# Second layer's blocks: GpSimd copies the second slots' rows, and pooling's small products are laid out anew

## The edit

`send_rows` copies each batch's pooled rows into the second slot's room on GpSimd: 64 of the 128 columns ahead of the first send, 64 ahead of the second, which waits for both copies. ScalarE writes them once. The hidden product is split into four matmuls of 32 columns of weights, one a batch, that write four groups of 32 partitions, so tanh runs over 128 partitions by 128 instead of 32 by 512; the scores become four products with a weight matrix that is zero outside the batch's 32 rows. The pooled rows are made by transposing plT (TensorE against the identity) instead of by a second product, so that they now wait for plT, and pnT is free after one product.

```diff
-        vB = second_w[0:A1, A1 + E1 + 2 * FS:]
+        vB = second_w[:, A1 + E1 + 2 * FS:]
...
-        th = sb("th", [A1, W])
+        th = sb("th", [P, P])
...
                     for s in range(2):
+                        half = slice(s * (P // 2), (s + 1) * (P // 2))
+                        g.tensor_copy(rows[1][:, b, half], rows[0][:, b, half]).then_inc(row_doubled, 1)
+                        if s == 1:
+                            pool.wait_ge(row_doubled, 2 * (b + 1))
                         g.indirect_dma_start(xs1_dram, bass.IndirectOffsetOnAxis(ap=places1[:, b, s:s + 1], axis=0),
                                              rows[s][:, b, :], None).then_inc(rows_sent, 16)
...
             def hidden(k):
                 pe.wait_ge(x2T_ready, k + 1)
-                pe.matmul(ps_chain[k % 2][0:A1, :], w1c, x2T[k % 2], start=True, stop=True).then_inc(th_in_ps, 1)
+                for t in range(BLK):
+                    m = pe.matmul(ps_chain[k % 2][A1 * t:A1 * (t + 1), 0:P], w1c, x2T[k % 2][:, t * P:(t + 1) * P], start=True, stop=True)
+                m.then_inc(th_in_ps, 1)
...
-                pe.matmul(ps_chain[k % 2][:, :], vB, th[:, :], start=True, stop=True).then_inc(bend_in_ps, 1)
+                for t in range(BLK):
+                    m = pe.matmul(ps_chain[k % 2][:, t * P:(t + 1) * P], vB[:, t * P:(t + 1) * P], th[:, :], start=True, stop=True)
+                m.then_inc(bend_in_ps, 1)
...
             def pooled_rows(k):
-                pe.wait_ge(pnT_ready, k + 1)
+                pe.wait_ge(plT_ready, k + 1)
...
-                    m = pe.matmul(ps_rows[k % 2][:, t * P:(t + 1) * P], pnT[:, t * P:(t + 1) * P], x2[:, BLK * k + t, :], start=True, stop=True)
+                    m = pe.transpose(ps_rows[k % 2][:, t * P:(t + 1) * P], plT[k][:, t * P:(t + 1) * P], ident[:, :])
...
             pooled_turned(1)
+            logits(1)
             pooled_rows(1)
-            logits(1)
...
-                s.activation(th[:, :], ps_chain[k % 2][0:A1, :], ACT.Tanh, bias=b1_col[0:A1]).then_inc(th_done, 1)
+                s.activation(th[:, :], ps_chain[k % 2][:, 0:P], ACT.Tanh, bias=b1_col).then_inc(th_done, 1)
...
                     act.wait_ge(pl_in_ps, k)
-                    act.wait_ge(ro_in_ps, k)
...
-                for r in rows:
-                    m = s.activation(r[:, BLK * k:BLK * (k + 1), 0:P], ps_rows[k % 2][:, :].rearrange("p (b d) -> p b d", b=BLK), ACT.Identity)
-                m.then_inc(ro_ready, 1)
+                s.activation(rows[0][:, BLK * k:BLK * (k + 1), 0:P], ps_rows[k % 2][:, :].rearrange("p (b d) -> p b d", b=BLK), ACT.Identity).then_inc(ro_ready, 1)
```

More of the change, by code:

```diff
@@ L115, in attention_moe_kernel @@
         cbias = sb("cbias", [P, 3])
-        second_w = sb("second_w", [P, A1 + E1 + 2 * FS + P])
+        second_w = sb("second_w", [P, A1 + E1 + 2 * FS + W])
         w1c = second_w[:, 0:A1]
@@ L382, in attention_moe_kernel @@
         rows_sent = sem("rows_sent")
+        row_doubled = sem("row_doubled")
         plan1_ready = sem("plan1_ready")
@@ L1958, with apart @@
     below = lambda rows, w: _np.concatenate([w, _np.zeros((rows - w.shape[0], w.shape[1]), f32)], axis=0)
+    def apart(v, t):
+        w = _np.zeros((BLK, A1, P), f32)
+        w[t] = v
+        return w.reshape(P, P)
     laid["rest_w"] = _np.concatenate([wo.T, _np.broadcast_to(col("L0_cond_bo"), (P, P)), laid["L0_ffn_gate_w"], every("L0_cond_bo"),
-                                      every("L0_ffn_gate_b"), grouped(laid["L0_cond_bv"].reshape(1, P)).T, below(P, col("L1_cond_b1"))], axis=1)
+                                      every("L0_ffn_gate_b"), grouped(laid["L0_cond_bv"].reshape(1, P)).T, _np.tile(col("L1_cond_b1"), (BLK, 1))], axis=1)
     laid["second_w"] = _np.concatenate([laid["L1_cond_W1"], laid["L1_ffn_gate_w"].T, laid["L1_ffn_sw_gate"], laid["L1_ffn_sw_up"],
-                                        below(P, _np.broadcast_to(col("L1_cond_v"), (A1, P)))], axis=1)
+                                        _np.concatenate([apart(col("L1_cond_v"), t) for t in range(BLK)], axis=1)], axis=1)
     laid["wgu1"] = _np.concatenate([laid["L1_ffn_w_gate"], laid["L1_ffn_w_up"]], axis=2).transpose(1, 0, 2).reshape(P, E1 * 2 * F1)
```

## The program it belongs to

```python
def _L1_cond_ref(hidden, W1, b1, v, prompt_type_ids):
    B, S, D = hidden.shape                       # 16, 128, 128; A = 32
    attn_in = jnp.tanh(jnp.einsum('bsd,da->bsa', hidden, W1) + b1)
    scores = jnp.einsum('bsa,a->bs', attn_in, v)
    ...                                          # mask by prompt type
    masked_scores = jnp.where(mask, scores[:, None, :], NEG_INF)
    p = jax.nn.softmax(masked_scores, axis=-1)
    cnt = jnp.sum(mask, axis=-1).astype(hidden.dtype)
    pooled = jnp.einsum('bjl,bld->bjd', p, hidden) / cnt[..., None]
    return pooled
```

## Where the time went without the edit

| What | Value |
|---|---|
| median time of 3 runs | 411.69 us (411.53 to 416.92) |
| profiled execution: its time, its span | 413.29 us, 411.5 us |
| TensorE busy | 357.2 us (87%) |
| VectorE busy | 268.8 us (65%) |
| ScalarE busy | 244.3 us (59%) |
| GpSimd busy | 190.6 us (46%) |
| 265 to 330 us: first product of the second layer's blocks to the first tile of the experts | granted clock 0.82 up to 280, then 1.00 |
| 345 to 400 us: experts' tiles | TensorE 51.7 us, GpSimd 33.9 us of 55 |
| load of one tile of the lists, from issue to landing | median 1.9 us |
| results sent by GpSimd (L744), share of the chain of waits from 270 to 400 us | 15.7% |

### Its profile

One profiled execution on the slowest core, in us unless ns is written; L12 is line 12 of the kernel. 1 busy time (PEld: TensorE's weight loads), 2 busy tenths in 40 slices (PEclk: granted clock), 3 DMA queues, 4 the chain that ended last, 5 costly groups with the idle time before them and its releaser, 6 DMA issues.

```text
span 411.5 us, 10395 instructions
## 1 busy us (share of the span) xinstructions
PE 357.2 (87%) x2765; PEld 272.6 (66%) x2765; DVE 268.8 (65%) x1133; ACT 244.3 (59%) x743; POOL 190.6 (46%) x273
## 2 busy tenths in 40 slices
PE   4999999899999856999999995499986889999960
PEld 4677766677777525899999993165672557777740
DVE  4476888888888883666665663758467336565662
ACT  2599988899999914555556553358755124444420
POOL 5422244344535346445555555107737305666660
PEclk9999999999999965999999998589999969999995
DMA  7605999999998044668667670501101112332355
GB/s 158 98 16 191 379 269 227 226 236 210 197 236 143 16 131 107 164 179 204 177 189 194 196 205 12 180 24 46 54 27 53 52 33 70 87 80 81 84 166 161
DMA packets 61073, 57.16 MB, mean 139 GB/s; under 512 B 6042, under 2 KB 49703, under 8 KB 60768
## 3 DMA queue, kind: packets, MB, share of 16 engines
q1 hardware_dynamic: 56288, 48.10, 47.7%
q0 software_dynamic: 4736, 8.47, 6.3%
HBM read 36.12 MB, written 21.73 MB: 141 GB/s over the span
## 4 chain that ended last, share of the span: by engine, by line
PE 51%; DVE 12%; issue 12%; DMA 11%; POOL 7%; ACT 5%; SPq 1%; POOLq 1%; DVEq 0%; ACTq 0%
PE bank L896 7%; PE bank L767 7%; PE bank L901 6%; PE bank L778 6%; POOL layer_outputs L744 5%; PE bank L792 4%; PE bank L1023 3%; DMA xfT<-in_xfT_dram 3%; DMA layer_outputs<-w_all 2%; DVE mx L1411 2%; DMA qexp<-layer_outputs 2%; PE bank L1103 1%; PE bank L821 1%; PE bank L979 1%; POOL layer_outputs L702 1%
## 5 line engine op out<-in xcount | busy, mean ns | idle before, releaser
L1215 ACT ACTIVATE hT<-bank,w 128x128 f32<-128x128 f32 x176 | 51.0, 368 | 40.1 <-PE bank L896 39.7
L1151 ACT ACTIVATE ps<-bank,ntop 128x128 f32<-128x128 f32 x256 | 71.6, 385 | 3.1 <-DVE ntop L1412 3.1
L744 POOL DMA_INDIRECT layer_outputs<-w_all x40 | 39.7, 993 | 38.4 <-issue 19.5
L1411 DVE TENSOR_REDUCE mx<-bank 128x4 f32<-128x512 f32 x64 | 43.9, 686 | 15.3 <-PE bank L767 14.9
L896 PE MATMUL bank<-xT,w 128*128 128x128 f32 x352 | 49.1, 284 | 2.1 <-issue 0.8
L896 PEld LDWEIGHTS bank<-xT,w 128*128 128x128 f32 x352 | 44.6, 198 | 3.7 <-issue 2.8
L1160 ACT ACTIVATE pT<-bank 128x512 f32<-128x512 f32 x64 | 39.4, 616 | 8.3 <-PE bank L778 8.3
L778 PE MATMUL bank<-ident,ps 128*128 128x128 f32 x256 | 41.6, 286 | 1.2 <-ACT ps L1151 1.1
L732 POOL DMA_INDIRECT layer_rows<-rows_all,places x32 | 30.8, 963 | 24.7 <-DVE rows_all L1789 10.7
L767 PE MATMUL bank<-qexp 64*128 64x256 f32 x256 | 38.2, 419 | 0.1
L778 PEld LDWEIGHTS bank<-ident,ps 128*128 128x128 f32 x256 | 27.9, 142 | 15.3 <-issue 7.7
(11 more groups left out here) (329 smaller groups left out, 811.2 us busy)
## 6 DMA issues: line engine op xcount, KB each, us to landing
w<-in_L_ffn_w_dram SPq DMA_DIRECT2D x44, 258.0 KB, 3.3
layer_rows<-fill SPq DMA_DIRECT2D x10, 910.0 KB
w_all<-in_L_ffn_w_dram SPq DMA_DIRECT2D x24, 256.0 KB, 5.8
qexp<-layer_outputs SPq DMA_DIRECT2D x8, 512.0 KB, 4.0
xt<-layer_rows SPq DMA_DIRECT2D x45, 65.0 KB
w_all<-layer_rows SPq DMA_DIRECT2D x40, 65.0 KB, 1.9
xfT<-in_xfT_dram SPq DMA_DIRECT2D x16, 128.0 KB, 4.9
layer_rows<-fill SPq DMA_DIRECT2D x1, 1560.0 KB, 11.2
```

The costliest lines, as they stand in the source:

```text
L744: g.indirect_dma_start(ys1_dram, bass.IndirectOffsetOnAxis(ap=xt1[r][:, P:P + 1].bitcast(U32), axis=0), yb1[r][:, :], None, bounds_check=Y ...
L1151: m = s.activation(ps[g % 2][:, t, :], psA[g][:, t * P:(t + 1) * P], ACT.Exp, bias=ntop[:, h:h + 1])
L1215: s.activation(hT[r % 2][:, c, :], banks[c][:, 0:P], ACT.Gelu, bias=w1[r][:, F0 + c:F0 + c + 1]).then_inc(gelu_done, 1)
L1411: cm.link(v.tensor_reduce(ofg(mx), view, AX_X, ALU.max, negate=True))
```

## A guess before measuring

GpSimd's sends were to outlast the compute chain and bound the experts' loop, so the delay reaches the end. Last send 5.5 us later less 1.5 spare gave 4 us, 1 to 2 if hidden; 3 taken: 414.6 us, range 410.6 to 418.2.

## On the chip

Run time went up by 0.72%.

| | before | changed |
|---|---|---|
| median of 16 runs | 412.73 us (410.31 to 419.29) | 414.98 us (413.52 to 417.54) |
| profiled execution: time, span | 413.29, 411.5 us | 417.83, 416.1 us |
| TensorE, VectorE, ScalarE, GpSimd busy | 357.2, 268.8, 244.3, 190.6 us | 356.8, 270.0, 241.5, 199.8 us |

The ratio is 1.0072, with a 95% interval of 1.0044 to 1.0100: the change makes the kernel about 3 us slower. Compared again on another chip, beside two of the experiments, it was 1.0072 (1.0043 to 1.0100). Some executions of every kernel run more than 1.5% above its fastest at a lower granted clock: medians here are over all executions, ratios and mean clocks leave those out.

A forecast was written before the change was run, and what follows sets the result against it.

The forecast's parts named there:

- Which chain sets the start: At the experts' first tile: last shared MLP added at 329.60 us, first load landed about 328.1; longer sends would become later.
- the compute chain: TensorE and VectorE work in the second layer's blocks up to the last shared MLP's add, put at 329.60 us.
- The gain on the compute chain: Second layer's blocks: one 0.59 us eviction fewer each, tanh 0.67 to perhaps 0.4, TensorE savings; path 2 us shorter.
- The price of a pair of sends: On GpSimd, two copies and a 0.54 us gap for the wait: 3.26 us a pair, 0.74 more than 2.52.
- this case beside its main sum: Copies hide in the sends' 0.30 us gaps: a pair costs about 0.5 us more, experts start 1 to 2 us later.
- the 3 us that was taken instead: Slip of the experts' start chosen, beside 4 us by the main sum and 1 to 2 us with copies hidden.

## Looking back

### Why the prediction was right

**In short.** The forecast was 414.6 us, 2.9 us over before; measured were 414.98 us and a ratio of 1.0072, 3.0 us over. The main cause is the one it named, GpSimd's 32 copies between the sends. Taking them out of the changed kernel brought the ratio from 1.0072 to 0.9970 on the same chip, 4.2 us; the copies alone (with ScalarE's second eviction gone) put on the kernel before took 0.99% (4.1 us) more. The path from the copies to the 3 us was only in part the forecast one. It had the experts start 3 us later in all. Counted from the first layer's last send, they start at 74.9 us before, at 73.7 and 74.9 us in the two traces of the changed kernel, and at 76.2 us with the copies alone. That the total came out within 0.1 us of the forecast is luck.

**Which chain sets the start: right.** The forecast said that the compute chain ended 1.5 us after the sends and that the change would turn this round. Before, the experts' first tile came 0.1 us behind the last add of the shared MLP. With the copies alone that add ended at 328.8 us, and TensorE waited 2.28 us for the tile's load, up to 330.4. In the changed kernel's two traces the load was the later one by 0.2 and 2.1 us.

**The gain on the compute chain: right in size.** Forecast 2 us. Between the first layer's last send and the end of the last add, 74.8 us before became 72.9 us with the whole change but the copies and with the added weight columns loaded late, and 73.3 and 72.8 us in the changed kernel's traces. The first of these kernels had a ratio of 0.9965 (0.9929 to 1.0001), the change without its copies 0.9970 (0.9940 to 1.0001): a gain of 1.2 to 1.4 us, not clear of noise.

**The price of a pair of sends: too high.** The forecast counted both copies, of 0.25 us each, and a longer gap for the wait: 3.26 us in place of 2.52. Measured: 2.87 us. The copies do take 0.24 us, but they start right behind a send, and the idle time ahead of the next send shrinks from 0.30 to 0.16 us; the gap behind the awaited copy is 0.28 us, not the 0.54 read from the first layer's cast. So with the copies alone the last send started 2.8 us later (71.1 us behind the first layer's last send, 68.2 before), not 5.5, and the experts 1.3 us later. The forecast had this case beside its main sum, copies that hide in the gaps, about 0.5 us a pair and 1 to 2 us of start; it fits, and the 3 us that was taken instead lay above it.

**Missing: TensorE's clock.** 1.3 us later is not 4 us slower. With the copies alone the windows of 2 us from the first tile on show this (TensorE, weight loads, VectorE, ScalarE and GpSimd busy with counts, then the granted clock, DMA share, GB/s):

```profile
330.40:332.40 2.00, 1.46 (x3) 0.79 (x4) 0.29 (x1) 0.00 (x0) 0.00 (x0) 0.72 0.28 56
332.40:334.40 2.00, 1.42 (x4) 0.64 (x3) 0.54 (x2) 0.32 (x1) 0.00 (x0) 0.50 0.37 86
334.40:336.40 2.00, 1.87 (x6) 1.03 (x5) 0.54 (x2) 0.70 (x2) 0.00 (x0) 0.50 0.28 66
336.40:338.40 2.00, 2.00 (x10) 1.47 (x9) 0.54 (x2) 0.69 (x2) 0.00 (x0) 0.58 0.00 0
338.40:340.40 2.00, 2.00 (x13) 1.50 (x12) 1.28 (x4) 0.72 (x3) 0.67 (x1) 1.00 0.00 0
```

A granted clock of 0.50 is the lower of the two levels, 1.2 GHz. TensorE had waited 2.28 us for the tile, and then ran nearly 7 us at that level. With nine products that nothing reads put into the wait, the same windows read:

```profile
332.90:334.90 2.00, 1.26 (x4) 0.56 (x4) 0.42 (x2) 0.24 (x1) 0.00 (x0) 1.00 0.38 75
334.90:336.90 2.00, 1.25 (x6) 0.76 (x6) 1.03 (x4) 0.76 (x3) 0.00 (x0) 1.00 0.31 79
```

and the copies cost 0.47% in place of 0.99%, or 0.65% against a kernel before whose own short wait is filled in the same way. So of their 4 us some 1.4 to 2.1 us go with the clock that falls behind the wait. The first of these differences, 0.52%, is just clear of noise (0.08 to 0.96), the second, 0.34%, is not. The later start is 1.3 us more, and what is left, up to about 1.4 us, no trace places.

The kernel before is not free of this stretch. Its own trace has it, from about 331.9 to 338.7 us, behind a wait of 0.83 us:

```profile
331.70:333.70 2.00, 1.57 (x4) 0.97 (x5) 0.46 (x2) 0.09 (x2) 0.00 (x0) 0.53 0.27 67
333.70:335.70 2.00, 1.87 (x5) 0.93 (x4) 0.54 (x2) 0.70 (x2) 0.00 (x0) 0.50 0.00 0
```

A kernel with the same instructions there, which only loads wider weights, has none:

```profile
333.40:335.40 2.00, 1.28 (x6) 0.79 (x6) 1.00 (x4) 0.75 (x3) 0.00 (x0) 1.00 0.26 67
335.40:337.40 2.00, 2.00 (x11) 1.52 (x12) 0.93 (x3) 0.70 (x2) 0.00 (x0) 1.00 0.00 0
```

It took 81.8 us from the first tile to the end in the first and 78.5 in the second, 3.3 us apart. The Trainium skill ("TensorE: Matmul & The Clock Gate", "Part 1: The HAM clock gate") says that a clock gate follows TensorE's recent activity and that the point where it lets the clock rise moves between executions of one kernel. These two traces show the like for its fall: behind the same wait it fell in one and not in the other. With nothing put into the wait, three of four traces with the copies have the stretch (behind 1.07, 2.28 and 2.90 us; not behind 0.99) and two of four without them (all behind 0.83 us). That the copies make half clock more frequent is supported by the mean granted clock over the executions of each kernel. On one chip it was 0.947 before, 0.941 with the copies alone, 0.948 with all of the change but the copies and 0.935 with the whole change. On another it was 0.948 before, 0.949 with the short wait filled and 0.945 with the copies and the nine products. These means cover the whole kernel, so they don't say where the clock was lost.

**Missing: the wider weights.** The change loads 628 KB for `second_w` in place of 436, ahead of an input tile that TensorE waits for. In traces the wait for this tile was 0.8 to 1.5 us with the narrow load (six kernels) and 1.8 to 2.7 us with the wide one (three traces), the clock fell behind it in the wide ones and in one narrow one, and the attention's last eviction started at 154.4 to 158.0 us in place of 149.7 to 153.9. The times don't bear that size out: the wide load alone cost 0.39% (0.06 to 0.71), and loading the added columns late gained 0.19% with the copies there and nothing without. Some 0 to 2 us, not settled closer. The two profiled executions of the changed kernel (417.83 and 418.55 us) were the longest among its runs, so its traces show more of this than its usual executions.

So the total came out right partly because the start was priced too high, 3 us for 1.3 or less, and the clock and the weights not at all.

### What to carry to other kernels

When two chains meet at a start, a cost on the one that is not the later is free only up to its spare time, here 1.5 us, and work moved off a busy engine is better moved to one whose chain has more than that in hand. Once the wait grows, look at what the engine behind it does next: here TensorE ran nearly 7 us at half clock behind a wait of 2.3 us, and products that nobody reads, put into the wait, kept the clock up and took back some 1.4 to 2.1 of about 4 us. And check in more than one trace, since the same stretch came behind a wait of 0.8 us in one execution and not in another. Read the load sizes of a change too: laying a vector out in masked matrices moved 192 KB more ahead of an input that was awaited.

### What the runs showed of the hardware

- Four products with 32 columns of weights each, written to four groups of 32 partitions, overlap. The hidden product took 1.04 us at full clock as one product of 512 columns, and 0.42 us as four of 128. Each of its 32 records after takes 353 ns in the mean and all together 2.2 us, so about five run at a time, where for the products of full width it is two (282 ns, 32 records, 4.5 us). The timelines of TensorE before and after:

```profile
279.16 1.06 PE L987 MATMUL bank<-w_all 128*128 128x128 f32 x8
...
281.00 1.04 PE L964 MATMUL bank<-w_all,second_w 128*32 128x512 f32 x2
```

```profile
285.21 0.63 PE L996 MATMUL bank<-ident,w_all 128*128 128x128 f32 x4
285.77 0.42 PE L970 MATMUL bank<-w_all,second_w 128*32 128x128 f32 x8
```

- Turning the rows by the identity takes 0.63 us for four tiles (four records), where the products of before took 1.06 us (eight records).
- GpSimd starts a copy within 0.01 us of the end of an indirect send's span, and the idle time ahead of the next send is then 0.16 us instead of 0.30: two copies of 0.24 us cost a pair of sends 0.35 us, not 0.5 or more.
